# Two attentions in one pipeline: another bank table and another order of work on three engines

## The chip, the cores and the metric

The kernel runs on one core of a Trainium2 chip. The metric is the device time of one execution in microseconds; the kernel before took 3244.0 us as the median of 3 runs (3240.56 to 3250.72). The profile is that of one execution.

## The reference, cut to what matters

The reference is a network of two blocks. The change touches the stage of the first block that does the softmax attention of its two branches. Both read the same normalised x of 16 sequences with 512 positions, with 16 heads of 8 features each, so there are 256 pairs of sequence and head. Branch A multiplies its scores by a decay with distance, branch B is causal:

```python
# branch A: q, k and v come through a latent of 32 features
scores = jnp.einsum('bhqd,bhkd->bhqk', qh, kh) * scale
decay = jnp.exp(-LAMBDA_DECAY * TIME_STEP * jnp.abs(idx[:, None] - idx[None, :]))
scores = scores * decay[None, None, :, :]
attn = jax.nn.softmax(scores, axis=-1)
out = jnp.einsum('bhqk,bhkd->bhqd', attn, vh)
...
# branch B: q and k are rotated by position
scores = jnp.einsum('bhqd,bhkd->bhqk', q, k) / jnp.sqrt(jnp.float32(HD))
scores = jnp.where(causal, scores, -jnp.inf)
attn = jax.nn.softmax(scores, axis=-1)
y = jnp.einsum('bhqk,bhkd->bhqd', attn, v)
```

The output projections, the mixture of experts and the whole second block stand in other stages, which the change does not touch.

## The kernel before

The program is a row of stages: `fold_weights`, `front`, `attend`, `tail`, a rarely taken fallback, `route`, `experts`, and then `scan` for the second block. The function `attend` is the one that changes. It writes five instruction streams by hand, one for each engine; the engines meet only at semaphores.

One head (a pair of sequence and head) needs ten pieces of work, each with a bank of PSUM of its own (banks 0 to 5, table `BANK`; bank 6, `PV`, collects the products of probabilities and values, bank 7, `JOB`, holds transposes):

- A0 to A3: the transposed scores of branch A for the four blocks of 128 keys (`scores_a`, L689). VectorE multiplies part of them in place by a ratio (128, 256, 384 and 512 columns, L845), ScalarE takes the exponential into `pA` (L792).
- M0, M1, M2: the scores of branch B, only the causal part, for the sake of the row maximum (`scores_m`, L695). M0 is two matmuls of 128 and 256 columns, M1 one of 384, M2 one of 512. VectorE adds the mask and takes the maximum (L854); each reduction is followed by a short read of the accumulator, and the semaphore `maxed` is raised by it.
- T0, T1, T2: the transposed scores of branch B with the maximum already subtracted, for a head that is 8 steps older (`LAG`) (`scores_t`, L702). T0 has 512 columns, T1 384 and 128, T2 256. ScalarE takes the exponential into `pB` (L798), GpSimd cuts the future (L664, L667).

The loop over steps `e` handles head e in A and M and head e-8 in T. In a step each engine goes through its own list: `PE_ORDER` for TensorE, `ACT_ORDER` for ScalarE, `DVE_ORDER` for VectorE. A pair ("T1", 1) in `ACT_ORDER` means that the work belongs to the step before. An engine never goes past an item of its list whose semaphore is not there yet. Before TensorE writes into a bank, `free_bank` makes it wait until the previous user of that bank has been read: until its exponential is done (`exped`) or its maximum is taken (`maxed`). ScalarE waits for VectorE's ratio (`tilted`) ahead of an A piece, and for the matmul alone (`filled`) ahead of a T piece.

Every fourth step has more to do, since four heads share one accumulation (a group). For both branches there are four chunks of value matmuls, one for each block of keys (`values`, L722, four matmuls of 32 weight columns each; chunks of 512 columns for A, and of 512, 384, 256 and 128 columns for B). When the last chunk of a group is done, ScalarE copies bank 6 to SBUF (L781, the item "copy"), TensorE transposes the copy (`turn`, "OT", L735) and VectorE divides by the sums (the item "job": L825, L827). "MT" is the transpose of the maxima of a group (L739), with a short VectorE job behind it (L817). The dictionary `plan` says in which step and at which of three places, "at0", "at1" and "at2" of `PE_ORDER`, a chunk or a transpose is issued: `put(e, q, ...)` places it q // 3 steps after e, at place q % 3. The item ("copy", 0) looks for a finished group at place at0 of the same step, the item ("copy", 1) at at1 and at2 of the step before.

I call the four steps of a group r0 to r3, by e modulo 4. In the kernel before r0 has the last chunk of A (at0), the first chunk of B (at1) and MT (at2); r1 has the chunks 1, 2 and 3 of B (at0) and the OT of A (at2); r2 has chunk 0 of A (at0) and the OT of B (at2); r3 has the chunks 1 (at0) and 2 (at1) of A.

Of the kernel before, what the change touches and what calls it, by code (L numbers as in the profile page):

```python
# [466 lines left out]
def attend(nc, c, W, nb):  # L467
# [4 lines left out]
    with ExitStack() as ctx:  # L472
# [26 lines left out]
        pv, ot_cp, job, job_read, m_ready = (sem(n) for n in "pv ot_cp job job_read m_ready".split())  # L499
        v_step, p_step, ones, cut = (sem(n) for n in "v_step p_step ones cut".split())  # L500

        BANK = dict(A0=5, A1=4, A2=0, A3=1, M0=5, M1=3, M2=2, T0=3, T1=2, T2=4)
        PE_ORDER = ("at0", "A0", "M2", "T0", "A1", "A3", "at1", "A2", "at2", "M1", "M0", "T1", "T2")
        ACT_ORDER = (("A3", 1), ("copy", 1), ("T1", 1), ("T2", 1), ("A2", 1), ("copy", 0), ("T0", 0), ("A0", 0), ("A1", 0))
        DVE_ORDER = ("job", "A0", "M2", "A1", "A3", "A2", "M0", "M1")
        M_BLOCKS = {"M0": ((0, 0), (1, P)), "M1": ((2, 0),), "M2": ((3, 0),)}
        T_BLOCKS = {"T0": ((0, 0),), "T1": ((1, 0), (3, 384)), "T2": ((2, 0),)}
        T_AT = {"T0": (0, 512), "T1": (512, 512), "T2": (1024, 256)}
# [2 lines left out]
        def head_of(kind, e):  # L511

            n = e - (LAG if kind[0] == "T" else 0)
            return n if 0 <= n < HEADS else None
# [3 lines left out]
        for e in range(STEPS):  # L518
            for kind in PE_ORDER:
                if kind in BANK and head_of(kind, e) is not None:  # L520
                    key = (kind, head_of(kind, e))
                    nth["filled", key] = len(previous) + 1
                    previous[key] = last_in.get(BANK[kind])
                    last_in[BANK[kind]] = key
        counts = dict(tilted=0, maxed=0, exped=0)

        def count(name, key):
            counts[name] += 1
            nth[name, key] = counts[name]

        for e in range(STEPS):
            for kind in DVE_ORDER:
                if kind in BANK and head_of(kind, e) is not None:
                    count("maxed" if kind[0] == "M" else "tilted", (kind, head_of(kind, e)))
            for kind, late in ACT_ORDER:
                if kind in BANK and head_of(kind, e - late) is not None:
                    count("exped", (kind, head_of(kind, e - late)))
# [5 lines left out]
        put = lambda first, q, what: plan[first + q // 3, q % 3].append(what)  # L543
        pv_order, jobs = [], []
        for e in range(0, STEPS):
            if e % 4 == 0 and e >= 4:
                if 0 <= (e - 4 - LAG) // 4 < GROUPS:
                    g = (e - 4 - LAG) // 4
                    for q, chunks in ((1, (0,)), (3, (1,)), (3, (2, 3))):
                        put(e, q, ("PV", "T", g, chunks))  # L550
                    put(e, 8, ("OT", "T", g))
                if (e - 4) // 4 < GROUPS:
                    g = (e - 4) // 4
                    for j, q in enumerate((6, 9, 10, 12)):
                        put(e, q, ("PV", "A", g, (j,)))
                    put(e, 17, ("OT", "A", g))
                    put(e, 2, ("MT", "M", g))
# [10 lines left out]
        with nc.Block() as block:  # L568
# [108 lines left out]
            def _(pe):  # L677
# [9 lines left out]
                def scores_a(j, n):  # L687
                    slot = n // 4 % A_GROUPS
                    pe.matmul(ps[:, BANK[f"A{j}"], :], ak[:, slot, n % 4, j * P:(j + 1) * P], aq[:, slot, n % 4], start=True, stop=True).then_inc(filled, 1)  # L689

# [51 lines left out]
                for e in range(LAST):  # L742
                    for kind in PE_ORDER:
                        if kind in BANK:
# [25 lines left out]
            def _(act):  # L770
                for e in range(LAST + 1):
                    for kind, late in ACT_ORDER:
                        if kind == "copy":
# [27 lines left out]
            def _(dve):  # L801
# [28 lines left out]
                for e in range(LAST + 1):  # L830
                    for kind in DVE_ORDER:
                        if kind == "job":
# [1504 lines left out]
def program(nc, c):  # L2337

    c.update(scratch(nc))
    with ExitStack() as ctx:  # L2340
        W = weights(nc, ctx)
        R = {"rows": ctx.enter_context(nc.sbuf_tensor("rows", [P, 2 * E, 2], U32))}
        fold_weights(nc, c, W)
        front(nc, c, W, NB)
        attend(nc, c, W, NB)
        tail(nc, c, W, NB)
        bound_flag(nc, W, NB)
        flag = nc.values_load(W["flag"][0:1, 0:1], min_val=0, max_val=1)
        with nc.If(flag > 0):
            attend_any(nc, c, W, NB)  # L2350
        route(nc, c, W, R)
        experts(nc, c, W, R)
    with ExitStack() as ctx:
        V = block1_tensors(nc, ctx)
        scale_factors(nc, c, V)
        scan(nc, c, V, c["out"], NSEG)
# [15 lines left out]
```

## Time and profile before

| | |
|---|---|
| median of 3 runs | 3244.0 us |
| the profiled execution: its own time | 3244.0 us |
| its span | 3242.3 us |
| TensorE busy | 2791.2 us (86%) |
| VectorE busy | 2481.5 us (77%) |
| ScalarE busy | 1921.3 us (59%) |
| GpSimd busy | 1895.3 us (58%) |

The span is what the profiler's records cover; the execution's own time is 1.7 us longer. The stage `attend` runs from about 306 us to about 1397 us. The busy time of TensorE counts each matmul from its start to the arrival of its last result, so that in a dense stretch it reads as 100% even where short waits lie between the issues. The issues themselves are read from the start times.

### The profile page before, as it was taken

What the parts mean: (1) busy time and instruction counts of PE and PEld (TensorE: products, weight loads), DVE (VectorE), ACT (ScalarE), POOL (GpSimd) and SP (SyncE); (2) the same over time, 40 slices, a digit from 0 to 9 for tenths busy, and PEclk for the clock granted to TensorE, in tenths of its full rate; (3) what the DMA queues carried; (4) which work ended last, traced back from release to release, by engine and by line L of the source; (5) the groups of instructions that cost most, each with busy time, mean ns of one, the idle gap of its engine ahead of it and who ended that gap; (6) DMA issues with size and microseconds to landing.
All of it is one profiled execution on the core that took longest, in us unless ns stands there. A gap on an engine that the chain in (4) does not pass through costs nothing. (4 is left out here: it accounts for less than half of the span.)

```text
span 3242.3 us, 132427 instructions
## 1 busy us (share of the span) xinstructions
PE 2791.2 (86%) x55025; PEld 1639.4 (51%) x55025; DVE 2481.5 (77%) x7469; ACT 1921.3 (59%) x3909; POOL 1895.3 (58%) x2112
## 2 busy tenths in 40 slices
PE   5675999999999999974250899999999999999998
PEld 2332333333333333354130567766676677776666
DVE  3566888888888888856715687887888788778876
ACT  4565788888888888831000555555555555555543
POOL 4664122222222222231053899989999999999986
PEclk9877899999999999986565899999999999999999
DMA  3557433333433334175023000000000000000000
GB/s 112 192 184 240 97 92 98 91 89 94 100 93 91 92 93 102 38 238 149 0 41 87 10 11 11 11 7 8 11 11 11 11 11 11 11 11 11 4 7 11
DMA packets 179276, 210.15 MB, mean 65 GB/s; under 512 B 28592, under 2 KB 140144, under 8 KB 178416
## 3 DMA queue, kind: packets, MB, share of 16 engines
q1 hardware_dynamic: 176112, 200.25, 22.5%
q8 instruction: 439, 7.19, 1.0%
q0 software_dynamic: 2560, 1.35, 0.4%
q14 instruction: 165, 1.35, 0.2%
HBM read 125.10 MB, written 75.63 MB: 62 GB/s over the span
## 5 line engine op out<-in xcount | busy, mean ns | idle before, releaser
L792 ACT ACTIVATE at_pA<-at_ps 128x512 f32<-128x512 f32 x1024 | 562.2, 604 | 47.0 <-DVE at_ps L845 46.0
L845 DVE TENSOR_TENSOR at_ps<-at_ps,w_ratio 128x128 f32<-128x128 f32 (+3 forms) x1024 | 470.7, 494 | 126.7 <-PE at_ps L689 126.2
L664 POOL TENSOR_SCALAR_AFFINE_SELECT at_pB<-at_pB 128x128 f32<-128x128 f32 x256 | 74.8, 292 | 747.4 <-ACT at_pB L798 747.4
L854 DVE CUSTOM_DVE_ANT_0 at_junk<-at_ps,w_cmask 128x512 f32<-128x512 f32 (+3 forms) x1024 | 459.6, 486 | 1.4 <-PE at_ps L702 0.3
L2122 ACT ACTIVATE sc_ee<-sc_ps 128x512 f32<-128x512 f32 x256 | 153.1, 598 | 496.0 <-PE sc_ps L1978 494.7
L798 ACT ACTIVATE at_pB<-at_ps 128x512 f32<-128x512 f32 (+1 forms) x768 | 376.8, 529 | 106.6 <-PE at_ps L702 103.4
L689 PE MATMUL at_ps<-at_aq,at_ak 72*128 72x512 bf16 x1024 | 336.1, 390 | 40.5 <-DMA at_ak<-parts_scratch 35.8
L1942 POOL TENSOR_TENSOR sc_rb<-sc_rb,v_sin 128x512 f32<-128x512 f32 x256 | 326.3, 1275 | 48.6 <-DVE sc_ra L2166 47.8
L1978 PE MATMUL sc_ps<-sc_xT,v_wqkv 128*128 128x512 f32 x512 | 290.4, 650 | 18.9 <-DVE sc_ra L2166 16.7
L689 PEld LDWEIGHTS at_ps<-at_aq,at_ak 72*128 72x128 bf16 x1024 | 100.7, 98 | 400.6 <-DVE at_mx L854 112.7
L722 PE MATMUL at_ps<-at_pA,at_v 128*32 128x512 f32 x2048 | 275.9, 611 | 0.0
L695 PE MATMUL at_ps<-at_bk,at_bq 72*128 72x512 bf16 (+3 forms) x1024 | 247.5, 306 | 0.6 <-ACT at_pA L792 0.6
L702 PE MATMUL at_ps<-at_bq,at_bk 75*128 75x512 bf16 (+3 forms) x1024 | 237.2, 301 | 0.8 <-ACT at_pB L798 0.2
L2176 DVE TENSOR_TENSOR v_mem<-v_mem,sc_ps 128x520 f32<-128x520 f32 x256 | 172.0, 672 | 30.9 <-PE sc_ps L2002 23.1
L2002 PE MATMUL sc_ps<-v_uu,sc_skN 32*64 32x65 f32 x8192 | 186.3, 224 | 9.1 <-issue 6.5
L2165 DVE STREAM_SHUFFLE sc_rb<-sc_ps 128x512 f32<-128x512 f32 x256 | 188.9, 738 | 0.0
L1937 POOL TENSOR_TENSOR sc_sk<-sc_ee,sc_relu 128x512 f32<-128x512 f32 x128 | 163.0, 1273 | 42.5 <-ACT sc_ee L2125 41.9
L2054 PE MATMUL sc_ps<-v_wout,sc_oT 128*128 128x128 f32 x1024 | 182.9, 301 | 0.2
L2002 PEld LDWEIGHTS sc_ps<-v_uu,sc_skN 32*64 32x64 f32 x8192 | 148.0, 133 | 56.8 <-issue 52.1
L1937 POOL TENSOR_TENSOR sc_sq<-sc_ee,sc_relu 128x512 f32<-128x512 f32 x128 | 162.9, 1273 | 20.9 <-ACT sc_ee L2125 18.6
L2166 DVE TENSOR_TENSOR sc_ra<-sc_ps,v_cos 128x512 f32<-128x512 f32 x256 | 173.2, 677 | 0.0
L1945 POOL TENSOR_TENSOR sc_kr<-sc_ra,sc_rb 128x512 f32<-128x512 f32 x128 | 165.1, 1290 | 10.0
(313 smaller groups left out, 6265.9 us busy)
## 6 DMA issues: line engine op xcount, KB each, us to landing
parts_scratch<-fr_parts SPq DMA_DIRECT2D x64, 384.0 KB, 4.1
at_bq<-parts_scratch SPq DMA_DIRECT2D x192, 96.0 KB
at_bk<-parts_scratch SPq DMA_DIRECT2D x192, 96.0 KB
at_aq<-parts_scratch SPq DMA_DIRECT2D x192, 96.0 KB
at_ak<-parts_scratch SPq DMA_DIRECT2D x192, 96.0 KB
v_scratch<-fr_v SPq DMA_DIRECT2D x32, 352.0 KB, 4.2
at_v<-v_scratch SPq DMA_DIRECT2D x32, 352.0 KB, 3.5
parts_scratch<-fr_parts SPq DMA_DIRECT2D x32, 256.0 KB, 3.9
```

Of the source, the lines that this page charges most:

```text
L689: pe.matmul(ps[:, BANK[f"A{j}"], :], ak[:, slot, n % 4, j * P:(j + 1) * P], aq[:, slot, n % 4], start=True, stop=True).then_inc(filled, 1)
L695: ins = pe.matmul(ps[:, BANK[kind], col:col + wide], bq[0:ROWS, slot, n % 4, j * P:(j + 1) * P], bk[0:ROWS, slot, n % 4, 0:wide], start=Tr ...
L702: ins = pe.matmul(ps[:, BANK[kind], col:col + S - j * P], bk[:, slot, n % 4, j * P:(j + 1) * P], bq[:, slot, n % 4, j * P:S], start=True, ...
L722: ins = pe.matmul(ps[32 * s:32 * s + 32, PV, q0:S], v[:, b % 2, a, j, h * (HD + 1):h * (HD + 1) + 32], probs, start=(j == 0), stop=(j == N ...
L792: act.activation(pA[:, n % A_RING, j * S:(j + 1) * S], src, ACT.Exp).then_inc(exped, 1)
L798: act.activation(pB[:, n % T_RING, at:at + wide], src[:, 0:wide], ACT.Exp).then_inc(exped, 1)
L845: dve.tensor_tensor(src[:, 0:wide], src[:, 0:wide], W["ratio"][:, S - wide:S], ALU.mult).then_inc(tilted, 1)
L854: ins = dve.tensor_tensor_reduce(junk[:, P * j * (j + 1) // 2:P * (j + 1) * (j + 2) // 2], src[:, col:col + wide], W["cmask"][:, S - wide: ...
L1937: pool.tensor_tensor(sig[which][:, p % 4], ee[:, n % 2], relu[:, n % 2], ALU.add).then_inc(G["sg"], 1)
L1942: pool.tensor_tensor(by_pos(rb[:, n % 2]), by_pos(rb[:, n % 2]), table("sin", which), ALU.mult).then_inc(G["sn"], 1)
L1978: pe.matmul(ps[:, bank_of("qk"[which], p), :], V["wqkv"][:, col:col + P], xT[:, p // PAIRS % 2], start=True, stop=True).then_inc(G["pj"], 1)
L2002: ins = pe.matmul(ps[64 * hh:64 * hh + 64, 4 + f % 2, g * VE:(g + 1) * VE], skN[32 * f:32 * f + 32, p % 4, g, 64 * hh:64 * hh + 64], uu[32 ...
```

## The change

Four tables and the places in the plan are written anew. The set of instructions, their sizes and their data stay.

```diff
-        BANK = dict(A0=5, A1=4, A2=0, A3=1, M0=5, M1=3, M2=2, T0=3, T1=2, T2=4)
-        PE_ORDER = ("at0", "A0", "M2", "T0", "A1", "A3", "at1", "A2", "at2", "M1", "M0", "T1", "T2")
-        ACT_ORDER = (("A3", 1), ("copy", 1), ("T1", 1), ("T2", 1), ("A2", 1), ("copy", 0), ("T0", 0), ("A0", 0), ("A1", 0))
-        DVE_ORDER = ("job", "A0", "M2", "A1", "A3", "A2", "M0", "M1")
+        BANK = dict(A0=2, A1=4, A2=0, A3=1, M0=5, M1=4, M2=3, T0=5, T1=3, T2=2)
+        PE_ORDER = ("T0", "M2", "A0", "at0", "A1", "A3", "T1", "at1", "M0", "A2", "T2", "at2", "M1")
+        ACT_ORDER = (("copy", 1), ("T1", 1), ("T2", 1), ("A3", 1), ("A2", 1), ("copy", 0), ("T0", 0), ("A0", 0), ("A1", 0))
+        DVE_ORDER = ("M2", "A0", "A1", "job", "A3", "M0", "A2", "M1")
...
-                    for q, chunks in ((1, (0,)), (3, (1,)), (3, (2, 3))):
+                    for q, chunks in ((2, (0,)), (3, (1,)), (4, (2, 3))):
                         put(e, q, ("PV", "T", g, chunks))
-                    put(e, 8, ("OT", "T", g))
+                    put(e, 9, ("OT", "T", g))
...
-                    for j, q in enumerate((6, 9, 10, 12)):
+                    for j, q in enumerate((7, 8, 10, 12)):
                         put(e, q, ("PV", "A", g, (j,)))
```

After the change r0 has the last chunk of A at at0, and the first chunk of B and MT at at2; r1 has chunk 1 of B at at0, its chunks 2 and 3 at at1, and the OT of A at at2; r2 has the chunks 0 and 1 of A at at1 and at2; r3 has the OT of B at at0 and chunk 2 of A at at1. The pairs that share a bank are now A0 and T2, A1 and M1, M0 and T0, M2 and T1.

TensorE in a step r0 of the kernel before, from the last chunk of A to the end of the step (the semaphores that an instruction waits for stand in brackets; L722 on `at_pA` and `at_pB` are value chunks, L689 is A, L695 M, L702 T):

```order
L722 MATMUL at_ps<-at_pA,at_v 32x512 x4
L689 MATMUL at_ps<-at_aq,at_ak 128x512 [waits at_maxed,at_a_in0]
L695 MATMUL at_ps<-at_bk,at_bq 128x512 [waits at_exped,at_b_in0]
L702 MATMUL at_ps<-at_bq,at_bk 128x512 [waits at_maxed,at_m_in4]
L689 MATMUL at_ps<-at_aq,at_ak 128x512 [waits at_exped] x2
L722 MATMUL at_ps<-at_pB,at_v 32x512 [waits at_ot_cp,at_cut,at_v_in1]
L722 MATMUL at_ps<-at_pB,at_v 32x512 x3
L689 MATMUL at_ps<-at_aq,at_ak 128x512 [waits at_exped]
```

The same step of the changed kernel, from T0 at its start to the first chunk of B:

```order
L702 MATMUL at_ps<-at_bq,at_bk 128x512 [waits at_maxed,at_m_in2]
L695 MATMUL at_ps<-at_bk,at_bq 128x512 [waits at_exped,at_b_in4]
L689 MATMUL at_ps<-at_aq,at_ak 128x512 [waits at_exped,at_a_in0]
L722 MATMUL at_ps<-at_pA,at_v 32x512 x4
L689 MATMUL at_ps<-at_aq,at_ak 128x512 [waits at_maxed]
L689 MATMUL at_ps<-at_aq,at_ak 128x512 [waits at_exped]
L702 MATMUL at_ps<-at_bq,at_bk 128x384 [waits at_maxed]
L702 MATMUL at_ps<-at_bq,at_bk 128x128
L695 MATMUL at_ps<-at_bk,at_bq 128x128 [waits at_exped]
L695 MATMUL at_ps<-at_bk,at_bq 128x256
L689 MATMUL at_ps<-at_aq,at_ak 128x512 [waits at_exped]
L702 MATMUL at_ps<-at_bq,at_bk 128x256 [waits at_exped]
```

The last chunk of A stood ahead of the step's score matmuls; now T0, M2 and A0 stand ahead of it. M0, whose bank T0 filled, now follows three matmul pieces later.

VectorE in one ordinary step of the kernel before (L854 is M, first M2, later M0 in two parts and M1; L845 is A):

```order
L845 TENSOR_TENSOR at_ps<-at_ps,w_ratio 128x128
L854 ISA at_junk,at_mx<-at_ps,w_cmask 128x512
L854 ISA at_mx 128x1
L845 TENSOR_TENSOR at_ps<-at_ps,w_ratio 128x256
L845 TENSOR_TENSOR at_ps<-at_ps,w_ratio 128x512
L845 TENSOR_TENSOR at_ps<-at_ps,w_ratio 128x384
L854 ISA at_junk,at_mx<-at_ps,w_cmask 128x128
```

The same in the changed kernel:

```order
L854 ISA at_junk,at_mx<-at_ps,w_cmask 128x512
L854 ISA at_mx 128x1
L845 TENSOR_TENSOR at_ps<-at_ps,w_ratio 128x128
L845 TENSOR_TENSOR at_ps<-at_ps,w_ratio 128x256
L845 TENSOR_TENSOR at_ps<-at_ps,w_ratio 128x512
L854 ISA at_junk,at_mx<-at_ps,w_cmask 128x128
L854 ISA at_mx 128x1
L854 ISA at_junk,at_mx<-at_ps,w_cmask 128x256
L854 ISA at_mx 128x1
L845 TENSOR_TENSOR at_ps<-at_ps,w_ratio 128x384
L854 ISA at_junk,at_mx<-at_ps,w_cmask 128x384
```

M2 has moved ahead of A0, and M0 ahead of A2. On ScalarE the order is the old one except that A3 of the step before now comes behind T2; the copy of a group that ends at at0 still comes directly ahead of T0.

## Rows read from the trace of the kernel before

**Rows 1.** Windows: stretch, length, busy us of each engine, TensorE clock, DMA share, GB/s

```profile
306.00:355.00 49.00, 31.27 (x99) 9.30 (x100) 31.67 (x99) 18.64 (x33) 1.39 (x4) 0.51 0.69 145
366.00:1390.00 1024.00, 1021.11 (x7552) 395.94 (x7550) 892.64 (x3254) 906.18 (x1865) 283.48 (x754) 1.00 0.36 88
```

**Rows 2.** Waits, 400 to 1360 us: who waited for whom, total us, times, longest

```profile
PEld at_ps L695 <- ACT at_pA L792: 36.9, 116, 0.4
PEld at_ps L702 <- ACT at_pA L792: 24.9, 116, 0.4
```

**Rows 3.** Timeline of TensorE's matmuls over one group: start, us, instruction

```profile
801.07 0.39 PE L689 MATMUL at_ps<-at_aq,at_ak 72*128 72x512 bf16 x1
...
801.73 0.81 PE L689 MATMUL at_ps<-at_aq,at_ak 72*128 72x512 bf16 x3
...
802.38 0.60 PE L735 MATMUL at_ps<-w_ident,at_oT 128*128 128x128 f32 x4
...
802.82 0.65 PE L695 MATMUL at_ps<-at_bk,at_bq 72*128 72x384 bf16 x3
...
803.83 1.06 PE L722 MATMUL at_ps<-at_pA,at_v 128*32 128x512 f32 x8
...
804.83 0.39 PE L689 MATMUL at_ps<-at_aq,at_ak 72*128 72x512 bf16 x1
...
815.16 0.27 PE L739 MATMUL at_ps<-w_ident,at_mx 128*16 128x128 f32 x1
...
815.28 0.49 PE L695 MATMUL at_ps<-at_bk,at_bq 72*128 72x384 bf16 x3
...
816.03 1.50 PE L722 MATMUL at_ps<-at_pB,at_v 128*32 128x384 f32 x24
...
816.70 0.83 PE L722 MATMUL at_ps<-at_pB,at_v 128*32 128x256 f32 x16
...
817.46 0.39 PE L689 MATMUL at_ps<-at_aq,at_ak 72*128 72x512 bf16 x1
```

**Rows 4.** Timeline of TensorE's weight loads, with the idle time before one

```profile
803.12 0.11 PEld L695 LDWEIGHTS at_ps<-at_bk,at_bq 72*128 72x128 bf16 x2 [0.32 <-ACT at_pA L792]
```

**Rows 5.** Timeline of ScalarE, in the same step and near the stage's end

```profile
801.20 0.59 ACT L781 COPY at_oT<-at_ps 128x512 f32<-128x512 f32 x1 [0.15 <-PE at_ps L722]
...
801.99 0.60 ACT L798 ACTIVATE at_pB<-at_ps 128x512 f32<-128x512 f32 x1 [0.20 <-PE at_ps L702]
...
802.48 1.57 ACT L792 ACTIVATE at_pA<-at_ps 128x512 f32<-128x512 f32 x3
...
803.94 0.88 ACT L798 ACTIVATE at_pB<-at_ps 128x512 f32<-128x512 f32 x2
...
804.68 0.63 ACT L792 ACTIVATE at_pA<-at_ps 128x512 f32<-128x512 f32 x1
...
1385.61 0.59 ACT L781 COPY at_oT<-at_ps 128x512 f32<-128x512 f32 x1 [0.64 <-PE at_ps L722]
1386.10 3.99 ACT L798 ACTIVATE at_pB<-at_ps 128x512 f32<-128x512 f32 x9
```

**Rows 6.** Timeline of VectorE in the same step

```profile
801.50 0.30 DVE L845 TENSOR_TENSOR at_ps<-at_ps,w_ratio 128x128 f32<-128x128 f32 x1 [0.75 <-PE at_ps L689]
801.71 0.69 DVE L854 CUSTOM_DVE_ANT_0 at_junk<-at_ps,w_cmask 128x512 f32<-128x512 f32 x1
802.33 0.08 DVE L854 DVE_READ_ACCUMULATOR2_ANT at_mx<- 128x1 f32 x1
802.33 1.49 DVE L845 TENSOR_TENSOR at_ps<-at_ps,w_ratio 128x256 f32<-128x256 f32 x3
803.72 0.28 DVE L854 CUSTOM_DVE_ANT_0 at_junk<-at_ps,w_cmask 128x128 f32<-128x128 f32 x1
...
804.27 0.56 DVE L854 CUSTOM_DVE_ANT_0 at_junk<-at_ps,w_cmask 128x384 f32<-128x384 f32 x1
...
804.75 0.25 DVE L825 RECIPROCAL at_rr<-at_ps 128x16 f32<-128x16 f32 x1
```

## The prediction, made blind

> **What bounds the kernel now.** I read the page's 40 slices first: from about 360 us to 1390 us they show TensorE full, VectorE and ScalarE at seven to eight tenths. The windows say the same: 1021 of 1024 us busy on TensorE, 893 on VectorE, 906 on ScalarE, at a granted clock of 1.00 (2.4 GHz) [rows 1]. Everything that changes lies in this stretch. A busy matmul row includes its flight, so "full" hides small waits; the list of waits and the start times show them.
>
> One group of four heads takes 817.46 - 801.07 = 16.39 us [rows 3]. In its steps r1 and r2 TensorE waits twice: M0 waits for the exponential of A0, whose bank it reuses, and T2 waits for that of A1 [rows 2, 4]. From the start of M1 to the value chunk behind T2 it takes 803.83 - 802.82 = 1.01 us in r1, but 816.03 - 815.28 = 0.75 us for the same matmuls in r0, where nothing waits [rows 3]. That is 0.26 us twice in a group: 0.52. The rest, 15.87 us, is matmuls issued one behind the other. So TensorE's issue is the limit, and all that an order can win is about 0.52 us per group.
>
> **Units, from rows.** TensorE: a 512-column score matmul issues 0.22 after the one before (801.07 to 801.73 is three); M1 with M0, or T1 with T2, 0.32 (of it M0 or M1 0.16, T1 0.21, T2 0.11, in proportion to their columns); the three A of one row 0.65; an OT 0.44; MT 0.12; a value chunk of 512 columns holds TensorE for 1.00 us, and 0.11 us passes ahead of its first matmul (0.75 less twice 0.32) [rows 3]. ScalarE: an exponential of 512 columns frees the engine after 0.49 (two follow in 1.57 less 0.60) and is done after 0.60; T1 and T2 together take 0.74, T2 thus 0.25; a copy is followed by the next instruction after 0.49 (1385.61 to 1386.10); T0, issued at 801.51, reaches ScalarE at 801.99, 0.48 later [rows 3, 5]. VectorE starts 0.43 after the issue of a matmul; A0 takes 0.21, M2 0.62, A1, A3 and A2 1.39 together (0.33, 0.60, 0.46 by their columns), M0 0.55, M1 0.48, and the accumulator's read ends 0.08 behind [rows 3, 6]. From an exponential's end (802.48 + 0.60) to the weight load that waited for it is 0.04 [rows 4, 5]; I use it for VectorE too.
>
> **The change, part by part.** No instruction comes or goes, except that the chunks 1, 2 and 3 of B, one row of 1.43 us, are now split over at0 and at1. The 384-column chunk takes 0.67 and the other two 0.76 of it [rows 3]. A split adds one more entry of 0.11 and one more exit, for which I take the 0.14 by which a 512-column chunk (1.00) exceeds its two passes of 0.43. It cannot be under 0.11 nor over 0.25; I take 0.23 and get 16.10 us of pure issue, against 15.87. Were every wait gone, the group would be 0.29 us faster than 16.39. I now go through the four steps, with time 0 at the issue of T0.
>
> r0. T0 0, M2 0.22, A0 0.44, the last chunk of A 0.76 to 1.76, A1 1.76, A3 1.98, T1 2.20, then M0 would go at 2.41. But M0 now shares bank 5 with T0, and T0's exponential stands behind the copy of group A on ScalarE. The chunk was ahead of T0 on TensorE and is now behind it. Its last result is there 1.06 after its start, the copy begins at 1.90, T0's exponential at 2.39 and ends at 2.99: M0 goes at 3.04, 0.63 late. A0's exponential ends at 3.48, so T2, which shares A0's bank, goes at 3.53 instead of 3.42: another 0.11. Behind both stand the first chunk of B and the whole next step. Issue 4.28, waits 0.74: 5.02 us. ScalarE has room later (it frees at 0.56 of r1), so nothing more comes of it.
>
> r1. Issue 4.18. T1 follows M2's maximum with room (it goes at 1.99; the maximum is ready at 1.45), M0 at 3.09 has T0's exponential long since. Waits: 0. The copy of B moves behind A1's exponential on ScalarE, from about 3.23; T1's exponential ends at 4.32, just in time for M2 of the next step, which reuses its bank at 4.40.
>
> r2. There is nothing at at0 now. A1 shares bank 4 with M1, the last piece of the step before, issued 0.16 before time 0: VectorE has it at 0.22, its read ends at 0.79, A1 goes at 0.84 instead of 0.66, and all behind it moves by 0.18. T1 shares bank 3 with M2: VectorE is free for M2 at 0.70, ends with the read at 1.40, so T1 goes at 1.46 instead of 1.28: 0.18 more. Issue 4.15, waits 0.37: 4.52.
>
> r3. The OT of B stands at at0, and A1 and T1 come late enough. But M0 is now issued 2.85 after T0, only 0.65 before the next T0, which shares its bank. VectorE has its first part at 3.11 (128 columns arrive 0.26 after issue, by the 0.43 of 512 columns less the difference of 0.16), needs 0.55 and the read: 3.75. The next T0 goes at 3.80 instead of 3.49. Issue 3.49, wait 0.30: 3.80.
>
> The old waits of M0 and T2 in r1 and r2 are gone: value chunks or transposes now lie between. Sum: 5.02 + 4.18 + 4.52 + 3.80 = 17.52 us per group, 1.13 above 16.39. Of the 256 + 8 steps, 248 (heads 8 to 255) have A, M and T together: 62 groups, +70 us. The eight first steps, at the low clock, and the eight last, with T alone, lack one half of the pairs; I give them 0, with 4 us to either side. GpSimd, SyncE and the loads wait for events that come later by less than a microsecond and have whole steps of room. The other stages are the same instructions.
>
> The profiled execution took 3244.0 us (span 3242.3), which is also the median of the runs. 3244 + 70 = 3314 us.
>
> Bounds of the waits: if the copy and T0's exponential did not overlap, the 0.49 would be 0.59: +6 us in all. The 0.43 and 0.04 enter the waits of r2 and r3 four times in a group; 0.05 each way in them is 12 us. If VectorE's waits of r2 and r3 (0.67) vanish by some slack that I overlook, 42 us go. An OT behind T2's short matmul may show 0.1 of its weight load: +6 us.
>
> **Rivals.**
> (a) Only the copy costs: 16.10 + 0.74 = 16.84, +0.45 per group, +28 us: 3272. For it: my reading of r2 and r3 rests on small differences. Against it: both are bank pairs with a fixed chain, and VectorE was seen waiting 0.75 us for A0 [rows 6], so it does not run ahead.
> (b) The other side: the order does what its even spacing suggests, all waits go, and the issue of 16.10 decides: -0.29 per group, -18 us: 3226. It decides if T0's exponential ends by 2.37 in r0. That would need ScalarE to pass the copy, and against it stands ScalarE's list. Only if value chunks cost much less in the new places would this come near.
> (c) The gains and losses cancel to within 10 us: between (b) and (a).
> (d) The granted clock falls. In the first 49 us of the stage, where TensorE was busy 31 us of 49, the clock was 0.51, that is 1.2 GHz; in the dense stretch it was 1.00 [rows 1]. The new order leaves about 1.4 us of 17.5 empty, in pieces of up to 0.63, against 0.52 of 16.39. If a tenth of the groups ran at the low level, each would take some 15 us more (the issue doubles): 6 groups, +93 us on top: 3407. Against it: the empty share stays far under the 18 of 49 us. On this the Trainium skill, "TensorE: Matmul & The Clock Gate", section "A second HAM failure mode: psum-queue depth-cycling", says that a kernel whose TensorE idles briefly and often while cycling through PSUM banks can swing between the two levels; here the stretch with 0.52 us of such idling per group shows 1.00 throughout, so the trace does not bear it out so far.
>
> **How the numbers follow.** What a measurement of this kernel can tell from no change is about 0.3%, 10 us. Forecast, all three kinds of waits (3295 to 3335): 0.66. (a), or one of VectorE's two waits missing (3265 to 3295): 0.18. (b): 0.06. (c): 0.04. (d), or chains that feed on each other beyond 3335: 0.06. Predicted 3314, range 3270 to 3338: it takes in most of (a), and leaves out (b), (c) and (d) with 0.16. Faster 0.06, same 0.04, slower 0.90.
>
> **What would show it right or wrong.** In the changed profile the group should be 17.5 us long. In r0, M0's weight load should wait about 0.6 us for ScalarE with `at_pB` of L798 or the copy just ahead, and the exponential of T0 should start some 2.4 us after its matmul's issue instead of 0.48. In r2, A1 and T1, and in r0, T0 at its start, should wait 0.2 to 0.3 us for VectorE's L854. The clock should stay 1.00. If M0 is issued straight behind T1 in r0, the main term falls, and with it the prediction; if the waits for L854 are missing, (a) is right.

## The result: 85 us slower

The changed kernel took 3327.5 us (median of 4 runs, 3322.4 to 3337.5), the kernel before 3242.3 us beside it (4 runs, 3237.3 to 3250.7). The ratio is 1.0264, with a 95% interval of 1.0230 to 1.0298. The forecast was 3314, the range 3270 to 3338: the time lies inside it, and the slowdown is 85 us where 70 were forecast.

The stage's dense part reads differently at first sight. This is the window of the changed kernel that answers to [rows 1], with the same columns:

```profile
366.00:1390.00 1024.00, 973.73 (x6968) 349.25 (x6969) 849.89 (x3050) 853.91 (x1728) 265.56 (x692) 1.00 0.35 86
```

In the same 1024 us TensorE issued 6968 matmuls instead of 7552, and it now shows as idle for 50 us. The clock is 1.00 as before. The other waits are hidden in the busy time, which counts each matmul to its last result. These are the longest waits of the changed kernel's TensorE between 400 and 1360 us (who waited for whom, total us, times, longest); they answer to [rows 2]:

```profile
PEld at_ps L695 <- ACT at_pA L792: 100.7, 159, 0.8
PEld at_ps L689 <- DVE at_mx L854: 99.1, 162, 0.8
...
PEld at_ps L695 <- ACT at_pB L798: 84.7, 109, 0.8
...
PE at_ps L695 <- ACT at_pB L798: 24.2, 54, 0.5
PE at_ps L702 <- DVE at_mx L854: 18.2, 54, 0.3
```

A weight load that waits beside a running value chunk costs nothing, so the first totals overstate. The two rows of PE itself are real stops: M0 (L695) for the exponential of T0 (L798), and T0 (L702) for VectorE's maximum (L854), each 54 times, once for every group in the window. The waits of r2 don't show as idle time of PE at all; they are read from the weight loads and the start times.

One group, from T0 of r0 to T0 of the next r0, in the timeline of all engines (start, us, engine, instruction, the idle time before it and what ended it), cut to the rows of the chains:

```profile
811.03 0.38 PE L702 MATMUL at_ps<-at_bq,at_bk 75*128 75x512 bf16 x1 [0.34 <-DVE at_mx L854]
...
811.77 1.06 PE L722 MATMUL at_ps<-at_pA,at_v 128*32 128x512 f32 x8
...
812.90 0.58 ACT L781 COPY at_oT<-at_ps 128x512 f32<-128x512 f32 x1 [0.85 <-PE at_ps L722]
...
813.21 0.38 PE L702 MATMUL at_ps<-at_bq,at_bk 75*128 75x384 bf16 x2
...
813.38 0.60 ACT L798 ACTIVATE at_pB<-at_ps 128x512 f32<-128x512 f32 x1
...
814.04 0.11 PEld L695 LDWEIGHTS at_ps<-at_bk,at_bq 72*128 72x128 bf16 x2 [0.73 <-ACT at_pB L798]
...
814.53 0.10 PEld L702 LDWEIGHTS at_ps<-at_bq,at_bk 75*128 75x128 bf16 x1 [0.32 <-ACT at_pA L792]
...
816.02 0.38 PE L702 MATMUL at_ps<-at_bq,at_bk 75*128 75x512 bf16 x1
...
820.21 0.38 PE L702 MATMUL at_ps<-at_bq,at_bk 75*128 75x512 bf16 x1
...
820.50 0.55 DVE L854 CUSTOM_DVE_ANT_0 at_junk<-at_ps,w_cmask 128x384 f32<-128x384 f32 x1
820.98 0.08 DVE L854 DVE_READ_ACCUMULATOR2_ANT at_mx<- 128x1 f32 x1
...
821.11 0.12 PEld L689 LDWEIGHTS at_ps<-at_aq,at_ak 72*128 72x128 bf16 x2 [0.37 <-DVE at_mx L854]
...
821.59 0.08 DVE L854 DVE_READ_ACCUMULATOR2_ANT at_mx<- 128x1 f32 x1
...
821.72 0.11 PEld L702 LDWEIGHTS at_ps<-at_bq,at_bk 75*128 75x128 bf16 x2 [0.49 <-DVE at_mx L854]
...
824.82 0.38 PE L702 MATMUL at_ps<-at_bq,at_bk 75*128 75x512 bf16 x1
...
827.65 0.34 PE L695 MATMUL at_ps<-at_bk,at_bq 72*128 72x128 bf16 x2
...
828.03 0.29 DVE L854 CUSTOM_DVE_ANT_0 at_junk<-at_ps,w_cmask 128x128 f32<-128x128 f32 x1 [0.67 <-PE at_ps L695]
...
828.59 0.08 DVE L854 DVE_READ_ACCUMULATOR2_ANT at_mx<- 128x1 f32 x1
...
828.82 0.38 PE L702 MATMUL at_ps<-at_bq,at_bk 75*128 75x512 bf16 x1 [0.34 <-DVE at_mx L854]
```

Read the r0 chain from the top: the last chunk of A starts at 811.77, the copy at 812.90, T0's exponential at 813.38, 2.35 us after T0's issue where it was 0.48 before [rows 3, 5]. T1 is issued at 813.21, so M0 could have followed at about 813.42; its weight load goes at 814.04. (Between T0 and M0 the new list has M2, A0, the chunk, A1, A3 and T1, so M0 follows not three but six pieces later; it is still too early.) The steps are 4.99, 4.19, 4.61 and 4.00 us, together 17.79.

| step | forecast | measured |
|---|---|---|
| r0 | 5.02 | 4.99 |
| r1 | 4.18 | 4.19 |
| r2 | 4.52 | 4.61 |
| r3 | 3.80 | 4.00 |

Less the forecast issue times (4.28, 4.18, 4.15 and 3.49), the waits are 0.71 us in r0, none in r1, 0.46 in r2 and 0.51 in r3: 1.68 us per group, against 0.52 in the kernel before.

The transposes MT (L739) of the second and of the last group stand 1017.0 us apart in the kernel before (355.87 and 1372.9) and 1103.5 us in the changed one (351.24 and 1454.7). Over 62 groups that is 16.40 and 17.80 us each: +86.4 us. The head of the stage is 4.6 us shorter (351.24 against 355.87), its end, from the last MT to the first matmul of the next stage, 1.0 us longer, and the spans differ by 3325.4 - 3242.3 = 83.1 us. So the loss lies in this stage, and nearly all of it in the repeated group.

### The profile page after: what moved, and what is told of

Its sections match the earlier page's. It is cut to its first block and busy times, and to the rows that moved or that the text cites. A ratio compares the mean times of both kernels' runs of the same rounds, so it can differ in the third digit from the quotient of the medians.

```text
span 3325.4 us, 132427 instructions
## 1 busy us (share of the span) xinstructions
PE 2828.7 (85%) x55025; PEld 1624.4 (49%) x55025; DVE 2496.5 (75%) x7469; ACT 1935.6 (58%) x3909; POOL 1901.3 (57%) x2112
## 3 DMA queue, kind: packets, MB, share of 16 engines
q0 software_dynamic: 2560, 1.35, 0.4%
q14 instruction: 165, 1.35, 0.1%
## 5 line engine op out<-in xcount | busy, mean ns | idle before, releaser
L792 ACT ACTIVATE at_pA<-at_ps 128x512 f32<-128x512 f32 x1024 | 576.8, 610 | 124.5 <-DVE at_ps L845 123.9
L854 DVE CUSTOM_DVE_ANT_0 at_junk<-at_ps,w_cmask 128x512 f32<-128x512 f32 (+3 forms) x1024 | 460.2, 487 | 137.1 <-PE at_ps L695 129.5
L845 DVE TENSOR_TENSOR at_ps<-at_ps,w_ratio 128x128 f32<-128x128 f32 (+3 forms) x1024 | 487.2, 493 | 59.5 <-PE at_ps L689 59.4
L798 ACT ACTIVATE at_pB<-at_ps 128x512 f32<-128x512 f32 (+1 forms) x768 | 401.8, 548 | 44.5 <-PE at_ps L702 40.7
L689 PE MATMUL at_ps<-at_aq,at_ak 72*128 72x512 bf16 x1024 | 355.8, 389 | 8.4 <-DMA at_ak<-parts_scratch 3.0
L695 PE MATMUL at_ps<-at_bk,at_bq 72*128 72x512 bf16 (+3 forms) x1024 | 271.5, 308 | 60.1 <-DMA at_bk<-parts_scratch 31.4
L702 PE MATMUL at_ps<-at_bq,at_bk 75*128 75x512 bf16 (+3 forms) x1024 | 266.4, 301 | 22.6 <-DVE at_mx L854 21.3
L722 PE MATMUL at_ps<-at_pA,at_v 128*32 128x512 f32 x2048 | 275.1, 609 | 0.0
L695 PEld LDWEIGHTS at_ps<-at_bk,at_bq 72*128 72x128 bf16 x1024 | 80.1, 98 | 283.9 <-ACT at_pA L792 122.1
L722 PE MATMUL at_ps<-at_pB,at_v 128*32 128x512 f32 (+3 forms) x2048 | 179.0, 445 | 2.3 <-issue 1.5
```

The lines of the kernel that those rows point to most:

```text
L695: ins = pe.matmul(ps[:, BANK[kind], col:col + wide], bq[0:ROWS, slot, n % 4, j * P:(j + 1) * P], bk[0:ROWS, slot, n % 4, 0:wide], start=Tr ...
L722: ins = pe.matmul(ps[32 * s:32 * s + 32, PV, q0:S], v[:, b % 2, a, j, h * (HD + 1):h * (HD + 1) + 32], probs, start=(j == 0), stop=(j == N ...
L792: act.activation(pA[:, n % A_RING, j * S:(j + 1) * S], src, ACT.Exp).then_inc(exped, 1)
L798: act.activation(pB[:, n % T_RING, at:at + wide], src[:, 0:wide], ACT.Exp).then_inc(exped, 1)
L845: dve.tensor_tensor(src[:, 0:wide], src[:, 0:wide], W["ratio"][:, S - wide:S], ALU.mult).then_inc(tilted, 1)
L854: ins = dve.tensor_tensor_reduce(junk[:, P * j * (j + 1) // 2:P * (j + 1) * (j + 2) // 2], src[:, col:col + wide], W["cmask"][:, S - wide: ...
```

## The experiments

Theory 1 is the chain through the shared banks. Its rivals: theory 2, that the new places of the value chunks cost the time; theory 3, that one engine's load bounds the whole group, so that single waits can't be removed for profit. Each kernel ran 5 to 12 times beside the kernel before. To compare with the changed kernel I take differences of ratios times 3242 us; such a difference is uncertain by 12 to 14 us. The traces measure the group itself much more finely, as the mean distance of the transposes MT over 50 to 58 groups of the dense part. It is 16.41 us in the kernel before and 17.79 in the changed one. No run changes the bank table alone.

**T0's exponential ahead of the copy.**

```diff
-        ACT_ORDER = (("copy", 1), ..., ("A2", 1), ("copy", 0), ("T0", 0), ("A0", 0), ("A1", 0))
+        ACT_ORDER = (("copy", 1), ..., ("A2", 1), ("T0", 0), ("copy", 0), ("A0", 0), ("A1", 0))
```

> The changed kernel, with one edit on ScalarE: in a step in which a group ends at at0, the exponential of T0 now stands ahead of the copy. Theory 1 (M0 waits for T0's exponential, which waits behind the copy, which waits for a value chunk that TensorE now issues behind T0): in r0 M0's wait of 0.73 on the weight load's row goes, T2 goes at 3.0 instead of 3.5 us after T0, since A0's exponential still stands behind the copy. The step falls from 4.99 to about 4.50, the group from 17.80 to 17.3, the time by 30 us, to about 3297. Theory 2 (the loss comes from the new places of the value chunks and the extra switches of TensorE, and the wait only shows slack that is there anyway): the time stays within 8 us of 3327, another wait takes the place.

Measured: 3293.0 us, ratio 1.0167 (1.0147 to 1.0187), 31 us less than the changed kernel. The group is 17.30 us, 30 us less over 62 groups. Its TensorE in r0:

```profile
814.35 0.38 PE L702 MATMUL at_ps<-at_bq,at_bk 75*128 75x512 bf16 x1 [0.34 <-DVE at_mx L854]
...
816.53 0.38 PE L702 MATMUL at_ps<-at_bq,at_bk 75*128 75x384 bf16 x2
816.75 0.33 PE L695 MATMUL at_ps<-at_bk,at_bq 72*128 72x128 bf16 x2
...
817.36 0.28 PE L702 MATMUL at_ps<-at_bq,at_bk 75*128 75x256 bf16 x1
...
818.85 0.38 PE L702 MATMUL at_ps<-at_bq,at_bk 75*128 75x512 bf16 x1
```

M0 follows T1 by 0.22 us, T2 goes 3.01 us after T0, and the step takes 4.50 us. Moving one name on ScalarE gave back over a third of the loss. The new places of the chunks are all still there, so theory 2 falls for this term.

**M2 ahead of T0, and at1 ahead of T1.**

```diff
-        PE_ORDER = ("T0", "M2", "A0", ...)
+        PE_ORDER = ("M2", "T0", "A0", ...)
```

> The changed kernel, with M2 issued ahead of T0 at the start of a step. Theory 1 (T0 at the start of r0 waits for VectorE to finish M0 of r3, 0.65 us long on the weight load's row): M2 fills 0.22 of the wait, so r3 is 0.2 us shorter, nothing else moves, group 17.6, time 14 us less, about 3313. Theory 2 (that wait is no loss, since VectorE or ScalarE would be late later anyway): no change within 5 us.

Measured: 3309.4 us, ratio 1.0224 (1.0203 to 1.0244), 13 us less than the changed kernel.

```diff
-        PE_ORDER = (..., "A1", "A3", "T1", "at1", "M0", ...)
+        PE_ORDER = (..., "A1", "A3", "at1", "T1", "M0", ...)
```

> The changed kernel, with at1 ahead of T1 instead of behind it. In r2 a value chunk then stands between A3 and T1. Theory 1 (T1 in r2 waits 0.2 us for VectorE to finish M2, whose bank it takes): the chunk covers that wait, r2 falls from 4.61 to about 4.40, the time by 13 us to about 3314. Theory 2: no change within 5 us.

Measured: 3307.7 us, ratio 1.0212 (1.0189 to 1.0234), 17 us less. The size of each is near the forecast of theory 1 (14 and 13 us), but with an uncertainty of about 13 us the times alone don't exclude 5 us or less. The traces do: the groups are 17.58 and 17.61 us long, which is 13 and 11 us less over 62 groups. They show the place too. With M2 first, T0 of r3 and the next T0 are these, 3.79 us apart instead of 4.00:

```profile
821.29 0.38 PE L702 MATMUL at_ps<-at_bq,at_bk 75*128 75x512 bf16 x1
...
825.08 0.38 PE L702 MATMUL at_ps<-at_bq,at_bk 75*128 75x512 bf16 x1
```

With at1 ahead of T1, r2 runs from 815.32 to 819.75, 4.43 us instead of 4.61, and r3 still takes 4.00.

**All three together.**

> The changed kernel with the three edits tried singly: T0's exponential ahead of the copy, M2 issued ahead of T0, at1 ahead of T1. Theory 1: the three waits lie in different steps (r0, r3, r2), so what the edits gave singly adds up. By the hand-worked steps that is 0.49 + 0.22 + 0.2 = 0.9 us of the group of 17.8, -57 us: about 3270; by the three measured times, -34, -18 and -20 us: about 3255. Still slower than the kernel before, since A1 still waits for M1, A0's exponential for the copy, part of T0's wait for M0 stays, and the value chunks of B stay split. Theory 3 (the waits share a cause, an engine that is the bound of the whole group, so that once one is gone the others give nothing): about 3290, no better than the first edit alone.

Measured: 3277.0 us, ratio 1.0105 (1.0088 to 1.0122), 52 us less than the changed kernel, where the hand-worked steps said 57; the three single gains add up to 61. By the groups it is 50 against 55 (16.98 us long). Theory 3, which wanted no more than the first edit's 31, falls. For what is missing the trace shows a new wait. At the start of r0:

```profile
823.54 0.33 PE L695 MATMUL at_ps<-at_bk,at_bq 72*128 72x384 bf16 x1
824.05 0.38 PE L695 MATMUL at_ps<-at_bk,at_bq 72*128 72x512 bf16 x1 [0.18 <-ACT at_pB L798]
824.26 0.38 PE L702 MATMUL at_ps<-at_bq,at_bk 75*128 75x512 bf16 x1
```

M1 issues in 0.16 us, so M2 could go at 823.70; it goes at 824.05. It shares bank 3 with T1, and T1 is now issued late, behind a value chunk, so its exponential is late. Most of these 0.35 us would have been spent waiting for M0 anyway: T0 goes 0.72 us after M1 here (824.26) and went 0.66 after it with the edit of M2 alone. The edit that helps r2 spoils a small part of the one that helps r3.

**The old places with the new orders and banks.**

```diff
-                    for q, chunks in ((2, (0,)), (3, (1,)), (4, (2, 3))):
+                    for q, chunks in ((1, (0,)), (3, (1,)), (3, (2, 3))):
-                    put(e, 9, ("OT", "T", g))
+                    put(e, 8, ("OT", "T", g))
-                    for j, q in enumerate((7, 8, 10, 12)):
+                    for j, q in enumerate((6, 9, 10, 12)):
```

> The changed kernel's banks and orders, with the places of chunks and transposes of the kernel before. Theory 1: in r0 the first chunk of B now stands ahead of M0 and covers the wait for the copy, but in r1 three chunks of B stand at at0, and the copy of B stands ahead of T0's exponential there: M0 waits about 0.6 us in r1, and the next T0 waits 0.4 to 0.5 for VectorE's M0 in r0 and r3, where M0 is now issued late. By hand the four steps are 4.6, 4.65, 3.6 and 4.6, the group 17.5, the time about 3312: nearly as slow as the changed kernel. Theory 2 (the new places are the cause): the time falls to that of the kernel before, 3242, or within 15 us of it.

Measured: 3361.5 us, ratio 1.0388 (1.0362 to 1.0413): 40 us more than the changed kernel. Theory 2 wanted a cure and is refuted, but my hand calculation for theory 1 missed too: it said 15 us less than the changed kernel. The steps are 4.67, 4.69, 4.39 and 4.67 us; three of them are near what was worked out (4.6, 4.65, 4.6), r2 is 0.79 us longer than its 3.6. Its weight loads show two waits there that I had not followed:

```profile
824.74 0.42 PEld L735 LDWEIGHTS at_ps<-w_ident,at_oT 128*128 128x128 f32 x4 [0.47 <-DVE at_on L827]
...
825.89 0.10 PEld L702 LDWEIGHTS at_ps<-at_bq,at_bk 75*128 75x128 bf16 x1 [0.66 <-DVE at_mx L854]
```

In r2 the chunk at at0 delays A1; VectorE's job of the group A stands behind A1 in its order, and the OT of B waits for that job, since both use the bank JOB. A3 and M0 stand behind the job on VectorE, and the next T0 waits for M0. I had worked out the start of M0 from its matmul alone and left out VectorE's queue ahead of it.

**The new places with the old orders and banks.**

> The kernel before with only the new places of value chunks and transposes; its banks and its three orders stay. By hand, chain by chain: r0 4.07, r1 3.28 of issue but then A0 of r2 waits 0.6 us for VectorE's M0 (3.87), r2 4.6 with 0.2 us of the same wait behind it (4.8), r3 4.16: group 16.9 against 16.40, time +31 us, about 3273. Theory 2 in a weaker form (the places cost by themselves, through more switches between value chunks and score matmuls): only the one extra split, 0.24 us per group, +15 us, about 3257.

Measured: 3276.4 us, ratio 1.0099 (1.0080 to 1.0118), 32 us more than the kernel before. Theory 1 said 31, the bare split 15. The four steps, from A0 to A0, are 4.05, 3.88, 4.79 and 4.21 us; worked out were 4.07, 3.87, 4.8 and 4.16. The main wait is where it was expected, at A0 of r2:

```profile
817.48 0.49 PE L702 MATMUL at_ps<-at_bq,at_bk 75*128 75x384 bf16 x3
818.38 0.39 PE L689 MATMUL at_ps<-at_aq,at_ak 72*128 72x512 bf16 x1 [0.41 <-DVE at_mx L854]
```

The three matmuls of T1 and T2 issue in 0.32 us, so A0's turn comes at 817.80. With no value chunk at at0 of r2, nothing stands between M0 and the next A0, which takes its bank, and A0 goes 0.58 us late, when VectorE is done with M0. So either half alone is slower than the kernel before, the new orders and banks by 3.9% and the new places by 1.0%, and both together lie between them.

**Two orders meant to beat the kernel before.** The first issues A1 second:

```diff
-        PE_ORDER = ("at0", "A0", "M2", "T0", "A1", "A3", "at1", "A2", "at2", "M1", "M0", "T1", "T2")
+        PE_ORDER = ("at0", "A0", "A1", "M2", "T0", "A3", "at1", "A2", "at2", "M0", "M1", "T1", "T2")
-        ACT_ORDER = (..., ("copy", 0), ("T0", 0), ("A0", 0), ("A1", 0))
+        ACT_ORDER = (..., ("copy", 0), ("A0", 0), ("T0", 0), ("A1", 0))
-        DVE_ORDER = ("job", "A0", "M2", "A1", "A3", "A2", "M0", "M1")
+        DVE_ORDER = ("job", "A0", "A1", "M2", "A3", "A2", "M0", "M1")
```

> The kernel before with A1 issued second on TensorE and VectorE (A0, A1, M2), the exponentials in the order A0, T0, A1, and the last four in the order M0, M1, T1, T2. The two waits of r1 and r2 of the kernel before (M0 for A0's exponential, T2 for A1's, 0.26 us together) should fall to 0.12: A1's exponential then starts 1.76 us after the step's first matmul instead of 1.90, M0's bank is free before its turn, M1's just in time. r1 and r2 take 3.62 instead of 3.76, the group 16.1, the time 17 us less: about 3225, 0.5% faster than the kernel before. If the bound were the mean load of the engines and not these chains, nothing would move (within 5 us).

Measured: 3235.4 us, ratio 0.9985 (0.9972 to 0.9998): 5 us less than the kernel before, a third of what I expected. r1 takes 813.55 to 817.22, 3.67 us, but r2 takes 817.22 to 820.96, 3.74 us, hardly less than the old 3.76. ScalarE in r2:

```profile
818.12 0.60 ACT L792 ACTIVATE at_pA<-at_ps 128x512 f32<-128x512 f32 x1 [0.33 <-DVE at_ps L845]
```

A0's exponential starts 0.90 us after A0's issue: it waits for VectorE, whose job of about half a microsecond stands ahead of A0 in that step. A1's exponential, two places behind it, then starts 1.87 us after the step's first matmul (819.09), where I had taken 1.76.

The second gives each of the four reused banks work to cover its wait:

```diff
-        PE_ORDER = ("at0", "A0", "M2", "T0", "A1", "A3", "at1", "A2", "at2", "M1", "M0", "T1", "T2")
+        PE_ORDER = ("at0", "A0", "M2", "T0", "A1", "A3", "at1", "A2", "T1", "M1", "M0", "at2", "T2")
-                    put(e, 8, ("OT", "T", g))
+                    put(e, 7, ("OT", "T", g))
-                    for j, q in enumerate((6, 9, 10, 12)):
+                    for j, q in enumerate((5, 8, 10, 12)):
-                    put(e, 17, ("OT", "A", g))
+                    put(e, 16, ("OT", "A", g))
```

> The kernel before (its banks, its orders on ScalarE and VectorE) with four moves on TensorE: T1, M1, M0 in this order behind A2, at2 behind M0 and ahead of T2; the transposes of the finished groups at at1 instead of at2; the first two value chunks of A one place earlier (at2 of r1 and r2). Chain theory: in r1 and r2 the transposes (0.44) stand ahead of A2, so that M1, M0 come after T0's and A0's exponentials (own times 1.95 and 2.11 us, needed 1.56 and 2.05), and T2 stands behind a chunk of 1.1 us, at 3.4, well after A1's exponential at 2.54. Both waits of the kernel before go, and M0 stays early enough (3.3 needed, 3.5 available) for the next A0. r1 and r2 take 3.50 instead of 3.76, the group 15.9, the time 32 us less: about 3210. If T2's exponential, now issued at 3.4, holds up ScalarE or the next A1 (bank 4, needed at 4.16, free at 4.17), some 0.1 us per step comes back: 3220. If the mean load bounds the group: no change.

Measured: 3216.9 us, ratio 0.9937 (0.9920 to 0.9954): 20 us less than the kernel before, the fastest of all. Its steps r1 and r2 on TensorE (A0 to A0):

```profile
819.77 0.39 PE L689 MATMUL at_ps<-at_aq,at_ak 72*128 72x512 bf16 x1
...
821.52 0.38 PE L702 MATMUL at_ps<-at_bq,at_bk 75*128 75x384 bf16 x2
821.74 0.49 PE L695 MATMUL at_ps<-at_bk,at_bq 72*128 72x384 bf16 x3
822.16 1.06 PE L722 MATMUL at_ps<-at_pA,at_v 128*32 128x512 f32 x8
823.16 0.28 PE L702 MATMUL at_ps<-at_bq,at_bk 75*128 75x256 bf16 x1
823.28 0.38 PE L689 MATMUL at_ps<-at_aq,at_ak 72*128 72x512 bf16 x1
...
826.84 0.39 PE L689 MATMUL at_ps<-at_aq,at_ak 72*128 72x512 bf16 x1
```

They take 3.51 and 3.56 us instead of 3.76, and T1, M1, M0, the chunk and T2 follow one another without a gap. In the dense part the group, as the mean distance of the transposes MT, is (1330.8 - 401.3) / 58 = 16.03 us, against (1340.4 - 404.9) / 57 = 16.41 in the kernel before: 0.38 less, or 24 us over 62 groups. Expected were 0.5. A1 goes 0.04 us late in r2, behind the exponential of T2, whose bank it takes; T0 goes 0.04 us late in r3, behind VectorE's M1, and the step r3 takes 4.21 instead of 4.16 (1243.48 to 1247.69 in another group). The rest of the difference I have not followed.

## Why the prediction held, point by point

- *TensorE's issue is the limit, the best order wins at most 0.52 us per group.* Nothing contradicts it: the last experiment took away nearly all of the waits of r1 and r2 and won 0.38 us. That no order can win more is not shown.
- *r0, the copy ahead of T0's exponential: 0.74 us.* Held to 0.03 us in the step, and the first experiment took 31 us away where 30 were expected.
- *r1: no wait.* Held.
- *r2, A1 behind M1 and T1 behind M2: 0.37 us.* Both waits are there, but the step has 0.09 more, so this term was somewhat too small. VectorE began M1 not at 0.22 us of the step, as the sum had it, but at 0.29 (820.50 against 820.21), since A2 held it until then; A1 and all behind it came that much later.
- *r3, T0 behind M0: 0.30 us.* This term was mis-sized: the wait was 0.51. I had VectorE begin with M0's first part 0.26 us after its issue. The semaphore is raised by the second of M0's two matmuls alone, and VectorE began 0.38 us after the first issue (827.65 to 828.03). T0 then went 0.15 us after the accumulator's read had ended, where I had taken 0.04. The code says the former plainly (`ins.then_inc` stands behind the loop over the blocks of M0). The latter goes with the number of semaphores: this T0, the first of a group, waits for `at_m_in` as well. In the kernel with the old places, T0 of r0 again went 0.15 us after the read of M0 had ended (830.42 to 830.57), and the T0 ahead of it, which waits for `at_maxed` alone, 0.07 (825.83 to 825.90).
- *The head and the end of the stage: 0, 4 us either way.* They gave -4.6 and +1.0 us. Of the 4.6, 3.4 were there at the first MT (333.5 against 336.9), with the clock at 0.50 in both kernels, and 1.35 of these already at the first A0, which waits for its DMA (318.26 against 319.61). The head alone lay just outside the 4 us; the end made up for a part of it.
- *The sum: 62 groups, +70 us.* The group came out 0.28 us longer than forecast, +17 us, and the head and end took 4 back: 83 in the trace.
- *One split of the chunks of B, 0.23 us.* Not separated by a run. In the trace the two pieces hold TensorE for 0.79 us each, 1.58 against the old 1.43, and each has an entry of 0.09 to 0.11: 0.24 to 0.26 us more.
- *The rivals.* (a) is out by the trace and by the experiments on r2 and r3: it gave these steps no wait. (b) and (c) are out by the time. (d) is out for the dense part, where the clock was 1.00; a small piece of it is below.

## What to carry to other kernels

Where two pieces of work share a buffer and their engines go through fixed lists, write down for each pair what stands between the first one's issue and the second one's turn, in microseconds, and what stands ahead of the reader in the reader's own list. A wait on an in-order engine (here a copy that waits for a value chunk) belongs behind, not ahead of, the item that someone else's buffer depends on. Follow also the reader's queue, not only the arrival of its data: my misses, in the prediction and in the experiment with the old places, came mostly from there or from which of several instructions raises the semaphore and how many semaphores the next one waits for.

## What the runs showed of the hardware

The granted clock was not steady at the head of the stage in the changed kernel. TensorE, in order of time:

```profile
345.45 1.07 PE L722 MATMUL at_ps<-at_pA,at_v 128*32 128x512 f32 x8
...
350.63 0.34 PE L695 MATMUL at_ps<-at_bk,at_bq 72*128 72x128 bf16 x2 [0.45 <-ACT at_pB L798]
...
356.38 0.63 PE L695 MATMUL at_ps<-at_bk,at_bq 72*128 72x512 bf16 x1
...
358.65 1.94 PE L722 MATMUL at_ps<-at_pA,at_v 128*32 128x512 f32 x8
...
361.13 1.07 PE L722 MATMUL at_ps<-at_pA,at_v 128*32 128x512 f32 x8
```

A value chunk took 1.07 us at 345, 1.94 at 358 and 1.07 again at 361: for some 6 us the engine ran at half of its speed, after it had already reached 2.4 GHz. Before it fell it had waited several times, 0.45 us for one M0. In the dense part, with waits of the same size in every group, the clock of the window stayed at 1.00.

That these waits brought the fall is not shown. Of the ten traces six fall back to 0.50 for 6 to 10 us, from 352 us or a little later: the changed kernel, the ones with M2 first, with at1 ahead of T1, with the old places and with the new places alone, and also the fastest kernel of all (from about 352 to 359). The other four rise once and stay at 1.00, among them the kernel before, where A0 waited 0.58 us at 357.9, and the one with T0's exponential ahead of the copy, where T0 waited 1.50 us for a DMA at 348.7, after the clock had risen.
